# Differential attention: a table of PSUM banks, an eighth pair of maxima ahead of the loop, and group norm folded into the output weights

## What was changed

The parts are made together:

- Eight pairs of maxima are helped instead of seven, so that 16 maxima come before the loop and all of the first two units.
- The ring of banks becomes a table with the banks of each of a unit's eight steps, and two other tables for the units around an output turn. A maximum's two banks are always neighbours. The waits are taken from who used each bank before.
- Of the second pair's queries, the half for the first unit is loaded before the last parts are stored; the other half after.
- The group norm's factor goes into a copy of the output weights; ScalarE only subtracts the mean. Its offset goes through TensorE.
- x is added by TensorE in PSUM (from its transposed copy), and the separate load of x is gone. The layer norm reads PSUM; ScalarE copies the two own tiles to x1.
- GpSimd takes powers of one column at a time, the factors of the own tiles later and together.

```diff
-HELPED = 7
+HELPED = 8
-M_AHEAD = 14
+M_AHEAD = 16
...
-RING_BANKS = (1, 0, 6, 5, 4, 3, 2)
-TAIL_BANK = (2, 0, 4)
+TAIL_BANK = (0, 2, 5)
+PLAIN = "01 26, 34 50, 12 34, 56 12, 0 34 56, 12 30, 45 16, 23 45".split(", ")
+TURNED = "01 26, 34 50, 12 34, 56 01, 2 34 56, 01 2 43, 56 0 14, 23 56".split(", ")
+AFTER_TURNED = "01 23, 45 60".split(", ") + PLAIN[2:]
...
+def bank_users():
+    users = []
+    for i in range(TAIL):
+        u, kt = divmod(i, TILES)
+        turned = u - 1 in TURNS[0:2]
+        row = (TURNED if turned else AFTER_TURNED if u == 0 or u - 2 in TURNS[0:2] else PLAIN)[kt].split()
+        if kt == SHIFT_AT:
+            users.append(("shift", u + 1, 0, int(row.pop(0))))
+        users += [("max", i + M_AHEAD, a, int(bank)) for a, bank in enumerate(row.pop(0))]
...
+        users += [("s", i, a, int(bank)) for a, bank in enumerate(row[0])]
...
+            def second_queries(c, loaded):
+                for a in range(2):
+                    src = qk_rows[0].rearrange("s (h d) n -> h s d n", d=DH)[2 + a][:, :, c * 512:c * 512 + 512]
+                    rows = slice(HALF_ARRAY * a, HALF_ARRAY * a + HEAD_ROWS)
+                    sp.dma_start(q_stack[rows, 1, c * 512:c * 512 + 512], src).then_inc(z[loaded], 16)
...
             stacks(1, (1,))
+            second_queries(0, "stacks_ld1")
             parts_to_rows(3)
...
-                    stacks(1, (0,))
+                    second_queries(1, "stack1_rest")
...
-                if ring_bank("max", b, 0) > ring_bank("max", b, 1):
-                    v.tensor_reduce(to, m_slot(b), AX.X, ALU.max, negate=True).then_inc(z["m_read"], 1)
-                else:
-                    v.tensor_reduce(to[:, 1:2], ps[:, 0, :], AX.X, ALU.max, negate=True)
-                    v.tensor_reduce(to[:, 0:1], ps[:, 6, :], AX.X, ALU.max, negate=True).then_inc(z["m_read"], 1)
+                v.tensor_reduce(neg_parts[:].rearrange("p r t c a -> p (r t c) a")[:, at, :], m_slot(b), AX.X, ALU.max,
+                                negate=True).then_inc(z["m_read"], 1)
...
-            v.tensor_tensor(gn_scale[:], gn_rstd[:], cols[:, 6:7], ALU.mult).then_inc(z["dve_c"], 1)
-            cnt[0] += 1
-            chain(v.tensor_tensor(gn_diff[:], gn_rstd[:], lam[:, 7:8], ALU.mult))
-            v.scalar_tensor_tensor(gn_shift[:], gn_mean[:], gn_diff[:, 0:1], cols[:, 7:8], ALU.mult, ALU.add).then_inc(z["gn_norm"], 1)
+            v.tensor_scalar(w_o[:], w_attn[:, 3, :], gn_rstd[:, 0:1], cols[:, 6:7], ALU.mult, ALU.mult).then_inc(z["gn_norm"], 1)
...
-            act.wait_ge(z["gn_norm"], 1)
+            act.wait_ge(z["gn_centre"], 1)
             for n in range(NEAR):
-                nc.scalar.activation(normT[:, n * P:(n + 1) * P], ps[:, HALF_BANK[0], n * P:(n + 1) * P], ACT.Identity, bias=gn_shift[:, 0:1],
-                                     scale=gn_scale[:, 0:1]).then_inc(z["normT_done"], 1)
+                nc.scalar.activation(normT[:, n * P:(n + 1) * P], ps[:, HALF_BANK[0], n * P:(n + 1) * P], ACT.Identity, bias=gn_mean[:, 0:1]).then_inc(z["normT_done"], 1)
+            for k in range(1, NEAR):
+                act.wait_ge(z["ln_st"], k + 1)
+                nc.scalar.copy(x1[:, k, :], ps[:, SUM_BANK[k], 0:D]).then_inc(after.y_added, 1)
...
-                v.tensor_tensor(x_in[:, k, :], x_in[:, k, :], ps[:, k, 0:D], ALU.add).then_inc(after.y_added, 1)
...
-                v.bn_stats(ln_stats[:, k, :], x_in[:, k, :]).then_inc(z["ln_st"], 1)
+                v.bn_stats(ln_stats[:, k, :], ps[:, SUM_BANK[k], 0:D]).then_inc(z["ln_st"], 1)
...
+            def sum_in(n):
+                mm(ps[:, SUM_BANK[n], 0:D], bias_sel[:], bias_of(bias_rows, "L0_attn_bo"), start=True, stop=False)
+                mm(ps[:, SUM_BANK[n], 0:D], gn_b_wide[:], w_attn[:, 3, :], start=False, stop=False)
+            def x_in(n):
+                mm(ps[:, SUM_BANK[n], 0:D], xT[:, n * P:(n + 1) * P], ident[:], start=False, stop=False)
```

More of the change, by code:

```diff
@@ L39 @@
 STACK_3_AFTER, COPY_LAST = 6, 3
-V_AFTER = {2: (0,), 4: (1,), 7: (2,), 8: (3,), 11: (4,), 12: (5,), 13: (6, 7)}
+V_AFTER = {2: (0,), 4: (1,), 7: (2,), 8: (3,), 11: (4,), 12: (5,), 13: (6,), 14: (7,)}
 WARM_UP, GN_WARM, LN_WARM = 8, 5, 6
-LN_BANK = 3
+IDLE_BANK = 4
 STACK_WARM, START_WARM = (2, 8, 1, 5), 6
@@ L52 @@
 LAST_UNIT = STEPS - TILES
-LAST_TURN = LAST_UNIT - TILES + 3
+LAST_TURN = LAST_UNIT - TILES + 2
 V_SLOT = [p % 3 if p < 6 else 0 for p in range(PAIRS)]
@@ L58 @@
 SLOT_FIRST = [sum(SLOT_PAIRS[:s]) for s in range(3)]
-OUT_BANK = [7] * 14 + [6, 7]
+OUT_BANK = [7] * 14 + [4, 7]
 OUT_HALF = [u % 2 for u in range(14)] + [0, 0]
@@ L66 @@
 O_TURN_2_AT, O_TURN_3_AT = STEPS - 11, STEPS - 3
-RING_BANKS = (1, 0, 6, 5, 4, 3, 2)
-TAIL_BANK = (2, 0, 4)
[L71 to L85, removed]
+TAIL_BANK = (0, 2, 5)
[11 more added lines that the diff above has]
+        users += [("max", i + M_AHEAD, a, int(bank)) for a, bank in enumerate(row.pop(0))]
+        if turned and kt in (O_TURN_AT, O_TURN_AT + 1):
+            users.append(("turn", TURNS.index(u - 1), kt - O_TURN_AT, int(row.pop(0))))
+        users += [("s", i, a, int(bank)) for a, bank in enumerate(row[0])]
+    return users
+USERS = bank_users()
+BANK_OF = {user[0:3]: user[3] for user in USERS}
+LAST_USER, BEFORE = {}, {}
+for _user in USERS:
+    BEFORE[_user[0:3]] = LAST_USER.get(_user[3])
+    LAST_USER[_user[3]] = _user[0:3]
 def shift_bank(u):
-    return 6 if u in (0, UNITS - 1) else ring_bank("shift", u)
+    return 6 if u == 0 else 4 if u == UNITS - 1 else BANK_OF["shift", u, 0]
 LOAD_FROM, LOADS, PREPARE_FROM, PREPARE = 1, 3, 5, 4
@@ L162, in differential_attention @@
         gn_rstd = sb("gn_rstd", [P, 1])
-        gn_scale = sb("gn_scale", [P, 1])
-        gn_shift = sb("gn_shift", [P, 1])
+        w_o = sb("w_o", [P, D])
+        gn_b_wide = sb("gn_b_wide", [P, P])
         ln_stats = sb("ln_stats", [P, NEAR, 6])
@@ L190, in m_slot @@
         def m_slot(b):
[L191 to L201, removed]
+            at = SLOT_BANK[b % SLOTS] if b < HEAD else BANK_OF["max", b, 0]
+            return ps[:, at:at + 2, :]
         def m_free(pe, b):
             if b >= HEAD:
-                ring_free(pe, "max", b, 2)
+                banks_free(pe, ("max", b, 0), ("max", b, 1))
             elif b >= SLOTS and (b - SLOTS) % 2 == 0:
@@ L210, in m_free, with released, banks_free, last_read @@
                 pe.wait_ge(z["m_helped"], b - SLOTS + 1)
[L212 to L217, removed]
+        def released(user, bank):
+            if user is None:
+                return (("m_over", HEAD), ("m_helped", HEAD - 2), ("m_helped", HEAD), ("shiftT_sb", 1))[bank // 2]
+            kind, n, part = user
             return {"max": ("m_read", n - HEAD + 1), "s": ("e_done", 2 * n + part + 1), "shift": ("shiftT_sb", n + 1),
                     "turn": ("o_read", 2 * n + part + 1)}[kind]
[L221 to L231, removed]
+        def banks_free(pe, *users):
+            needed = {}
+            for user in users:
+                name, count = released(BEFORE[user], BANK_OF[user])
+                needed[name] = max(count, needed.get(name, 0))
+            for name, count in needed.items():
+                pe.wait_ge(z[name], count)
+        def last_read(pe, *banks):
+            for bank in banks:
+                name, count = released(LAST_USER[bank], bank)
+                pe.wait_ge(z[name], count)
         @block.sync
@@ L343, in steps @@
                 yield from experts_after.prepare(g, early_raw)
+            g.wait_ge(z["k_minus"], 1)
+            g.tensor_copy(gn_b_wide[:], cols[:, 7:8].broadcast_to([P, P])).then_inc(z["gn_b_wide"], 1)
             prepare = steps()
@@ L357, in _ @@
             for k in range(NEAR):
-                g.wait_ge(z["y_ln"], 2 * k + 2)
-                g.tensor_tensor(after.factors[:, k, :], variances[:, k, :], neg_half[:], ALU.pow).then_inc(z["ln_pow"], 1)
+                g.wait_ge(z["y_ln"], k + 1)
+                g.tensor_tensor(after.factors[:, k, 1:2], variances[:, k, 1:2], neg_half[:, 0:1], ALU.pow).then_inc(z["ln_pow"], 1)
+            g.wait_ge(z["y_ln"], NEAR + 1)
+            g.tensor_tensor(after.factors[:, 1:NEAR, 0], variances[:, 1:NEAR, 0], neg_half[:, 0:OWN], ALU.pow).then_inc(after.own_factors, 1)
         @block.scalar
@@ L533, in maximum @@
                 if u == 1:
[L534 to L537, removed]
+                    v.wait_ge(z["m_helped"], 2 * TILES)
+                    v.tensor_scalar(neg_top[:, 1], m_top[:, 4:8, :], -1.0, None, ALU.mult).then_inc(z["final"], 1)
                     return
@@ L552, in _ @@
             for u in range(UNITS):
-                if 0 < u < UNITS - 1:
+                if 1 < u < UNITS - 1:
                     extras.setdefault(TILES * (u + 1), []).append((maximum, u))
@@ L564, in _ @@
                                            accum_out=m_top[:, n, a:a + 1]).then_inc(z["m_helped"], 1)
-                if n == 3:
-                    maximum(0)
+                if n in (3, 7):
```

(87 more changed lines are left out.)

18 lines of the change are left out of this document (6 added, 12 removed).

## The computation

```python
# x: (2, 1024, 128), 16 heads of 8
q, k, v = x @ Wq + bq, x @ Wk + bk, x @ Wv + bv
lam = exp((lq1 * lk1).sum(-1)) - exp((lq2 * lk2).sum(-1)) + 0.8
attn = softmax(q @ k.T * dh**-0.5 * lam)          # per batch and head
out = attn @ v
mean, var = out.mean((1, 3)), out.var((1, 3))     # per batch and head: over all 1024 rows
normed = (out - mean) * rsqrt(var + 1e-5) * gn_w + gn_b
x = layernorm(x + normed @ Wo + bo)
# second block: RMS norm, attention in a window of 128 keys with sinks (16 heads of 64, 4 KV),
# projection, RMS norm, router with top 4 of 32 experts, experts, x added
x = layernorm(x + block2(x))
```

## Where the time went without the edit

| | |
|---|---|
| median of 3 runs | 298.39 us (280.14 to 309.45) |
| profiled execution, its time | 280.16 us |
| profiled execution, span of the slowest core (core 5) | 278.4 us, mean granted clock 0.981 |
| spans of the other cores | 276.0 to 277.0 us, clock 0.993 to 0.997 |
| busy in the span | PE 263.4, VectorE 221.0, ScalarE 208.1, GpSimd 72.1 us |
| L574, reduces of two banks | x99, 115.7 us |
| L577, reduces of one bank | x15, 10.3 us |
| L472, exponentials of one bank | x228, 124.0 us |
| L474, exponentials of two banks | x14, 13.2 us |

### Its profile

The page is one execution under the profiler, slowest core; times in us unless marked ns, Lnnn a source line. Parts: engine busy times, 40 slices in busy tenths (PEclk is TensorE's granted clock), DMA queues, the critical chain, the costliest instruction groups (busy, mean ns, idle before and its releaser), DMA issues.

```text
span 278.4 us, 6816 instructions; the slowest of 8 cores (276.0 to 278.4 us)
## 1 busy us (share of the span) xinstructions
PE 263.4 (95%) x2460; PEld 123.5 (44%) x2460; DVE 221.0 (79%) x458; ACT 208.1 (75%) x456; POOL 72.1 (26%) x127
## 2 busy tenths in 40 slices
PE   7999799999999999999999999999898999999991
PEld 3334122322232322223323323345666887899990
DVE  0768579999999899999999993146897647998762
ACT  3777569999999999999999999912589945756410
POOL 8050000000012422432133040003876501523001
PEclk9999869999999999999999999999999999999997
DMA  6564223334747000000000000000750000387200
GB/s 166 157 201 145 86 61 112 94 113 127 192 129 206 2 4 1 3 3 1 3 1 3 0 4 3 4 0 0 196 166 4 2 4 0 42 254 262 93 0 19
DMA packets 20268, 19.91 MB, mean 72 GB/s; under 512 B 3000, under 2 KB 17224, under 8 KB 20232
## 3 DMA queue, kind: packets, MB, share of 16 engines
q1 hardware_dynamic: 19116, 18.83, 23.3%
q10 hardware_dynamic: 1120, 0.66, 0.9%
HBM read 15.83 MB, written 3.31 MB: 69 GB/s over the span
## 4 chain that ended last, share of the span: by engine, by line
PE 36%; DVE 27%; issue 19%; DMA 6%; ACT 5%; SPq 2%; POOL 2%; POOLq 0%; DVEq 0%; ACTq 0%
DVE neg_parts L574 17%; PE ps L776 7%; PE ps L755 4%; DMA qk_rows<-parts 3%; PE ps L731 3%; PE ps_w L1354 2%; DVE neg_parts L577 2%; PE ps_w L1301 2%; DVE neg_parts L578 2%; ACT e_ring L472 2%; PE ps_e L1776 2%; PE ps L690 2%; SPq L254 2%; PE ps_w L1320 1%; PE ps_w L1371 1%
## 5 line engine op out<-in xcount | busy, mean ns | idle before, releaser
L472 ACT ACTIVATE e_ring<-ps 128x512 f32<-128x512 f32 x228 | 124.0, 596 | 12.8 <-PE ps L755 10.8
L574 DVE TENSOR_REDUCE neg_parts<-ps 128x2 f32<-128x1024 f32 x99 | 115.7, 1216 | 5.0 <-PE ps L731 4.7
L776 PE MATMUL ps<-e_ring,v_stage 128*32 128x256 f32 x1024 | 82.8, 398 | 0.9 <-ACT o_raw L440 0.9
L731 PE MATMUL ps<-k_stack,q_stack 48*128 48x512 bf16 x256 | 49.3, 385 | 1.8 <-DMA q_stack<-qk_rows 1.4
L755 PE MATMUL ps<-q_stack,k_stack 50*128 50x512 bf16 x256 | 50.4, 391 | 0.2
L776 PEld LDWEIGHTS ps<-e_ring,v_stage 128*32 128x32 f32 x1024 | 20.7, 109 | 45.0 <-ACT e_ring L472 29.5
L755 PEld LDWEIGHTS ps<-q_stack,k_stack 50*128 50x128 bf16 x256 | 12.3, 93 | 52.3 <-ACT e_ring L472 27.6
L328 POOL CAST shift<-neg_top 128x8 bf16<-128x8 f32 x15 | 2.8, 189 | 113.0 <-DVE neg_top L542 99.3
L1610 ACT ACTIVATE silu<-ps_e 128x256 f32<-128x256 f32 x32 | 12.4, 386 | 14.6 <-PE ps_e L1763 14.3
L690 PE MATMUL ps<-warm 128*128 128x512 bf16 x62 | 17.4, 413 | 1.2 <-DVE warm L490 1.2
L1759 PE MATMUL ps_e<-h2T_hi,w_hi 128*128 128x256 f32 x48 | 17.7, 368 | 0.0
(11 more groups left out here) (229 smaller groups left out, 392.2 us busy)
## 6 DMA issues: line engine op xcount, KB each, us to landing
w_raw<-in_L_ffn_W_up SPq DMA_DIRECT2D x6, 512.0 KB, 8.6
share_all<-share_rows SPq DMA_DIRECT2D x6, 512.0 KB, 5.1
w_down<-in_L_ffn_W_down SPq DMA_DIRECT2D x4, 512.0 KB, 6.0
qk_rows<-parts SPq DMA_DIRECT2D x4, 384.0 KB, 3.3
k_stack<-qk_rows SPq DMA_DIRECT2D x14, 96.0 KB
q_stack<-qk_rows SPq DMA_DIRECT2D x14, 96.0 KB
qk_rows<-parts SPq DMA_DIRECT2D x4, 256.0 KB, 3.6
parts<-in_L_ffn_W_up SPq DMA_DIRECT2D x4, 256.0 KB, 5.9
```

Of the source, the lines that this page charges most:

```text
L472: nc.scalar.activation(e_ring[:, i % E_RING, a, :], ps[:, ring_bank("s", i, a), :], ACT.Exp).then_inc(z["e_done"], 1)
L574: v.tensor_reduce(to, m_slot(b), AX.X, ALU.max, negate=True).then_inc(z["m_read"], 1)
L731: m = mm(m_bank(b, a), q_stack[rows, pair, q0:q0 + P], k_stack[rows, pair, 512 * c:512 * c + 512], start=True, stop=not less)
L776: m = mm(ps[row:row + 32, bank, at:at + 256].rearrange("p (t q) -> p t q", t=2), v_stage[:, kt, 2 * V_ORDER.index(pair) + a, :], e, start= ...
```

## Forecast, written ahead of the run

VectorE was taken to bound the attention loop, with a chain behind it. 1.2 + 0.5 + 0.2 + 2.0 + 0.4 + 1.1 = 5.4 us off 280.2 us gives 274.8 us; put at 275.2 us, range 271.5 to 280.5.

## Measured

Faster: a run takes 1.3% less time than it did.

The changed kernel takes 276.7 us (median of 10 runs, 276.14 to 298.21), the kernel before 288.2 us in the 10 runs beside it (278.55 to 309.45). In both lists the times above 290 us are executions in which some of the cores ran at a lower clock throughout; the ratio leaves them out. It is 0.987, 95% interval 0.985 to 0.990: the change makes the kernel 1.3% faster, 3.6 us of 280.2 us. The profiled executions took 280.16 us and 276.44 us.

What follows compares the result with a forecast made beforehand.

Steps and rivals of the forecast that it cites:

- the slowest core's fall of the clock: After the sparse loop start, one core's granted clock fell to 0.50; without the wait it should usually hold, gaining 2.0 us.
- The other terms: Gains forecast besides the clock's 2.0 us: 1.2 and 0.5 us in the loop, 0.2 at its start, 0.4 and 1.1 behind.
- The early queries: At the loop's start, loading half of pair 1's queries earlier removes TensorE's 1.40 us wait; net gain 0.2 us.
- the set-off: Ahead of the first scores, two more maxima and their helpers cost about 1.5 us, counted against the removed wait.
- The table and the eighth pair: In the attention loop, adjacent banks for every maximum gain 1.2 us, and an eighth helped pair about 0.5 us.
- 15 split reduces: In 15 loop steps, two single-bank VectorE reduces (1.37 us together) become one two-bank reduce of 1.216 us; 1.2 us gained.
- two shorter steps: The eighth helped pair turns two VectorE-bound loop steps into tail steps of 0.97 us each, gaining about 0.5 us.
- The feared waits for the second exponential: Some loop maxima wait for the second exponential of two steps before: 0.3 us per unit lost over 14 units.
- The normalisation: Behind the loop, centring during the power and scaling the weights gain 0.4 us; the last h comes about 1.1 us earlier.

## Review

### Why the prediction was right in direction and too large in size

The forecast was 5.4 us off 280.2 us, to about 275 us; measured are 3.6 us, ratio 0.987 (0.985 to 0.990). The time lay within the range.

**The step that failed.** The prediction took 2.0 us off for the slowest core's fall of the clock, as if the slowest core would then be one like the others. The fall did go, but at most 0.8 us of the 2.0 us came: the slowest core gained 3.8 us (278.4 to 274.6 us), core 0, which had no fall to lose, 3.0 us (276.0 to 273.0 us). Cores that begin late are the slowest in its place. The other terms added up to 3.4 us, near the 3.0 us of core 0, though each was off by itself.

**Main cause.** The change's gain hangs on the place of one load: the half of pair 1's queries that the first unit needs, issued ahead of the last stores. TensorE no longer waits for it at the loop's start (1.40 us on the slowest core before, 0.99 to 2.25 us over the eight). With that load moved alone, the kernel before goes to a ratio of 0.994 (0.991 to 0.998), and on every core the stretch from the first maximum's matmul to the last score pair, which is the whole attention loop with the maxima ahead of it, takes 160.7 to 160.9 us instead of 161.9 to 165.1 us. With all of the change but that, the ratio to the kernel before is 1.000 (0.997 to 1.003). On top of it the table of banks with the eighth pair give 1.3 us in that stretch (160.8 to 159.5 us), and the normalisation 1.0 us.

**The early queries: the wait was priced right, the set-off was not.** The prediction set the vanished wait of 1.40 us against about 1.5 us for two more maxima ahead of the first scores and put 0.2 us; its own two numbers give 0.1 us of loss. The load moved alone took 1.3 us off that stretch on core 0 (162.1 to 160.8 us), nearly the whole wait. The first scores do come 1.5 us later in the changed kernel, 14.7 us behind the first maximum instead of 13.2 us, but table and eighth pair together still gained 1.3 us with this in it. In the changed kernel the load's place is worth more than in the old one: with eight pairs ahead and the load late, TensorE stands 3.29 us, since nothing but pair 1's maxima is left to start.

**The clock's fall was seen rightly, priced low, and counted as if nothing could take its place.** In the stretch itself the slowest core lost 3.0 us (165.1 against 162.1 us on core 0). The fall was no oddity of one core: with the old loop and the new normalisation four of eight cores fell after the same kind of wait (1.37 to 2.35 us). Nor does the wait's length alone decide it: all eight cores of the kernel before waited, one of them 2.25 us at a full clock, and the one that fell 1.40 us. With the early load none of 32 profiled cores fell, in four kernels; two executions without a trace have one core each with a mean clock of 0.988 and 0.989, so falls aren't excluded. That the clock costs time by itself is shown by filler matmuls in the wait of the changed kernel with the load put back: the stretch took 162.5 instead of 164.2 us in the mean of eight cores, the kernel 279.5 instead of 280.9 us. The Trainium skill (TensorE: Matmul & The Clock Gate, HAM oscillation — how this bites in real kernels) describes this: a wait for a DMA lets the clock fall, and the work behind it starts slow. The trace of the kernel with the load put back agrees, with 0.50 from 31 to 34 us after a wait of 3.29 us.

**What the prediction left out: late cores.** Three cores of the changed kernel had their first maximum at 17.4 to 17.9 us, where its other five had it at 15.1 to 16.1 us, and ended at 274.0 to 274.6 us instead of 271.5 to 273.0 us. The profile before had no such core (15.0 to 16.1 us). Such cores came up in six of seven profiled kernels with the same eight filler matmuls ahead of the projections, the load of x kept or not. So between the two profiles the slowest core gave back 2.9 us at the start (15.0 to 17.9 us), where the forecast had none. They are probably not the change's doing: of 38 further executions of the kernel before below 290 us, 21 had a slowest core with a mean clock of 0.995 or more, which took 276.5 to 279.7 us (median 278.2 us). That these were late cores isn't shown, as they have no trace. But with such a clock they had no fall like that of the profile (mean clock 0.981), so in more than half of the executions removing the fall had nothing to give to the slowest core.

**The table and the eighth pair: right, a little high.** 1.7 us were forecast (15 split reduces and two shorter steps), 1.3 us came, with the cost of the two more maxima in it. The two weren't separated. The feared waits for the second exponential didn't show: VectorE idles only 2.1 us before its 112 reduces, against 6.7 us before.

**The normalisation: the wrong tile was priced.** 1.5 us were forecast from the last h, the last tile behind the layer norm, which did come 1.4 us earlier behind the group norm's power on core 0 (5.6 to 4.2 us). But the second block starts from the first h, and from the power to that one it went from 4.4 to 3.4 us. From the first h to the end both kernels take 86.3 to 86.5 us. VectorE still makes the first h only after the moments of all three tiles.

Added up for the slowest core: 5.6 us from the first maximum to the last score pair, 0.2 and 0.9 us behind it, less 2.9 us at the start, is 3.8 us: the measured 278.4 to 274.6 us. With the clock undisturbed in both, core 0, it is 2.4 + 0.1 + 1.0, less 0.4 and 0.1 us elsewhere: 276.0 to 273.0 us.

### What to carry to other kernels

- A wait that is small in the old trace is not the price of removing or keeping it in the new kernel: ask what else the engine could do during it once the order around it has changed. Here the same late load let TensorE stand for 1.40 us with seven pairs ahead and for 3.29 us with eight.
- A wait of TensorE has a second price, the slower work behind it at half clock. Filler matmuls in the wait separate the two (about 1.7 us for the clock, at most 3.0 us for the wait here), and the earlier load removes both.
- In a time that is the slowest of eight cores, compare the marks of each core, not only the slowest one's: a gain on one core is capped by the next slow one, here by a late start of about 2 us on three cores. And look at the cores of many executions before pricing what makes one profile's slowest core slow: a fall of the clock made it slow here, while in 21 of 38 other executions the slowest core's mean clock was 0.995 or more.

### What the runs showed of the hardware

A late core (first maximum at 17.2 us or later in every profile that has one) ran the first projections at about half rate, although the column of the granted clock reads 1.00 there. The changed kernel's timeline, core 2:

```profile
5.39 2.07 PE L693 MATMUL ps<-xT,w_attn 128*128 128x512 f32 x2 [0.62 <-DMA w_attn<-in_w_attn]
...
7.55 4.30 PE L693 MATMUL ps<-xT,w_attn 128*128 128x512 f32 x6
...
9.39 0.34 PEld L693 LDWEIGHTS ps<-xT,w_attn 128*128 128x128 f32 x1 [0.52 <-issue]
...
10.83 0.19 PEld L693 LDWEIGHTS ps<-xT,w_attn 128*128 128x128 f32 x1 [0.24 <-issue]
```

its busy times by stretch:

```profile
7.00:9.00 2.00, 2.00 (x5) 1.10 (x4) 0.71 (x2) 0.75 (x2) 0.39 (x5) 1.00 0.07 16
```

and the same kernel's core 3, whose first projection followed the fillers at once:

```profile
6.02 3.02 PE L693 MATMUL ps<-xT,w_attn 128*128 128x512 f32 x6
...
8.02 0.19 PEld L693 LDWEIGHTS ps<-xT,w_attn 128*128 128x128 f32 x1 [0.24 <-issue]
```

A weight load takes 0.34 us against 0.19 us, six matmuls 4.30 us (of which no wait is shown) against 3.02 us with 0.76 us of waiting for x on core 3. At 10.83 us the load takes 0.19 us on core 2 too, and the column has read 1.00 all the while. At this kernel's start the durations tell the clock, and the column doesn't. The Trainium skill (TensorE: Matmul & The Clock Gate, Seeing it yourself) says that these clock events have been seen unreliable and should be cross-checked; this row agrees. What decides which core is late stays open: core 0 of the changed kernel waited 1.42 us for the weights, longer than core 2 with 0.62 us, and wasn't late.

The one VectorE instruction that makes h takes 0.40 us from PSUM in the changed kernel, and 0.34 us from SBUF before. The Trainium skill (VectorE: DVE Perf Modes, Why PSUM operands drop a tier) states that a PSUM operand caps an fp32 operation at the slowest mode, 1x; the rows agree in direction, and the mode itself isn't shown by them. It costs 0.06 us a tile here, less than the 0.29 us additions that it replaces.
